# Scan layer: the sum over 16 states for both ten-step segments in one pass of 160-column matmuls

## The edit

Per block, the sum over states is one pass over both segments (16 matmuls of 160 columns for each of the two channel groups) instead of one pass per segment (80 columns each). The pass of block n stands where the sum of its second segment stood, between the two norm matmuls of block n + 1; the sum of the first segment at the end of a block's program is gone. The semaphore of the sum counts one per block instead of two. The last block had this form already, as a function of its own, and now uses the common one.

```diff
-        mm_y = steps("mm_y", 2)
+        mm_y = steps("mm_y", 1)
...
-                    mm_y.before(act, blk, RING, 2)
+                    mm_y.before(act, blk, RING, 1)
...
-            def outputs(blk, j, seg):
+            def outputs(blk, j):
 
                 if not there(blk):
                     return
-                hc_ready.need(pe, blk, seg + 1)
-                if seg == 0 and from_(blk, 1):
+                hc_ready.need(pe, blk, 2)
+                if from_(blk, 1):
                     yg_ready.before(pe, blk, 1, 1)
-                s6 = state[:, j % 2, seg].rearrange("p (q b n) t -> p q n b t", q=K, b=B)
-                for q in range(K):
-                    to = bank[5][:, (q * 2 + seg) * B * SEG:(q * 2 + seg + 1) * B * SEG]
-                    for n in range(NS):
-                        pe.matmul(to, ident[:], s6[:, q, n, :, 0:SEG], start=(n == 0), stop=False)
-                    ins = pe.matmul(to, d_diag[:, q], xc[:, j, q, :, seg * SEG:(seg + 1) * SEG], start=False, stop=True)
-                mm_y.mark(ins)
-
-            def last_outputs(j):
-
-                hc_ready.need(pe, BLOCKS - 1, 2)
-                yg_ready.need(pe, BLOCKS - 2, 1)
                 s6 = state[:, j % 2].rearrange("p s (q b n) t -> p q n s b t", q=K, b=B)
                 for q in range(K):
                     to = bank[5][:, q * 2 * B * SEG:(q + 1) * 2 * B * SEG]
...
                     ins = pe.matmul(to, d_diag[:, q], xc[:, j, q, :, 0:BLK].rearrange("p b (s t) -> p s b t", s=2),
                                     start=False, stop=True)
                 mm_y.mark(ins)
+                mm_y.close()
...
                 if is_last(blk, 1):
                     norms(blk, 1)
-                outputs(blk - 1, (j - 1) % RING, 1)
+                outputs(blk - 1, (j - 1) % RING)
                 if not is_last(blk, 1) and not is_last(blk):
                     norms(blk, 1)
                 project(blk + 3)
                 project_out(blk - 1)
-                if not is_last(blk):
-                    outputs(blk, j, 0)
-                mm_y.n = mm_norm.n = 0
+                mm_norm.n = 0
...
-            last_outputs((BLOCKS - 1) % RING)
+            outputs(BLOCKS - 1, (BLOCKS - 1) % RING)
...
-                mm_y.need(dve, blk, 1 if is_last(blk) else 2)
+                mm_y.need(dve, blk, 1)
```

## What the kernel has to compute

```python
def step(h, inp):                       # h: batch x 256 x 16
    dA_t, dB_t, x_t, C_t, t = inp
    h = h * dA_t + dB_t * x_t[:, :, None]
    nrm = jnp.sqrt(jnp.sum(h * h, axis=(1, 2), keepdims=True))
    fac = jnp.minimum(20.0 / (nrm + 1e-08), 1.0)
    h = jnp.where(t % 10 == 0, h * fac, h)
    y = jnp.einsum('bdn,bn->bd', h, C_t) + D_param * x_t
    return (h, y)
...
x_out = x_ssm * (gate * jax.nn.sigmoid(gate)) @ W_out.T
```

## Baseline

| what | before |
|---|---|
| time, median of three | 5727.27 us |
| span of the profiled execution | 5737.1 us |
| TensorE busy | 4240.0 us (74%) |
| VectorE busy | 4150.7 us (72%) |
| ScalarE busy | 2807.1 us (49%) |
| GpSimd busy | 2173.8 us (38%) |
| identity matmuls, 80 columns (L1808) | 6528 rows, 834.3 us |
| scans (L1928) | 104, 626.6 us |

### One profiled run, no edit

One profiled execution on the slowest core, in us unless ns is written; L12 is line 12 of the kernel. 1 busy time (PEld: TensorE's weight loads), 2 busy tenths in 40 slices (PEclk: granted clock), 3 DMA queues, 4 the chain that ended last, 5 costly groups with the idle time before them and its releaser, 6 DMA issues. The chain is left out here.

```text
span 5737.1 us, 83736 instructions
## 1 busy us (share of the span) xinstructions
PE 4240.0 (74%) x27706; PEld 3360.8 (59%) x27706; DVE 4150.7 (72%) x7570; ACT 2807.1 (49%) x5996; POOL 2173.8 (38%) x1370
## 2 busy tenths in 40 slices
PE   7888847777777777787777437777777777774587
PEld 4554535555555665565555337776777777774355
DVE  4555466666565666667666559999999999995688
ACT  4444434444444444454444255666666666660122
POOL 2433443333333333333333124444444444442233
PEclk9898878899899998899988767788888787885788
DMA  0000010000000000000000122222222222222200
GB/s 21 7 15 15 4 47 3 10 3 11 3 11 3 4 9 3 10 3 10 3 6 3 39 90 77 76 76 76 76 76 76 76 78 75 76 95 73 69 22 22
DMA packets 170114, 207.98 MB, mean 36 GB/s; under 512 B 50783, under 2 KB 161738, under 8 KB 163083
## 3 DMA queue, kind: packets, MB, share of 16 engines
q1 hardware_dynamic: 169867, 204.61, 10.9%
HBM read 174.10 MB, written 26.30 MB: 35 GB/s over the span
## 5 line engine op out<-in xcount | busy, mean ns | idle before, releaser
L1808 PE MATMUL c_bank<-c_state,c_ident 128*128 128x80 f32 x6528 | 834.3, 290 | 0.0
L1808 PEld LDWEIGHTS c_bank<-c_state,c_ident 128*128 128x128 f32 x6528 | 817.1, 207 | 18.6 <-issue 18.6
L1928 DVE TENSOR_TENSOR_SCAN c_state<-c_decay,c_state 128x2816 f32<-128x2816 f32 x104 | 626.6, 6025 | 21.6 <-ACT c_decay L1713 5.9
L1659 POOL TENSOR_TENSOR c_state<-c_state,c_rep 128x1280 f32<-128x1280 f32 x208 | 625.1, 3025 | 6.8 <-DVE c_state L1928 6.8
L1655 POOL TENSOR_TENSOR c_norm<-c_ssum,c_half_pow 128x8 f32<-128x8 f32 x103 | 238.7, 2317 | 1018.5 <-DVE c_ssum L1922 1018.5
L1707 ACT ACTIVATE c_decay<-c_dt,c_a_scale 128x160 f32<-128x160 f32 x1664 | 538.2, 421 | 5.2
L976 PE MATMUL b_bank<-b_w_qkv,b_hT 128*128 x768 | 438.6, 721 | 38.4 <-issue 24.6
L837 POOL TENSOR_TENSOR b_rstd<-b_var,b_minus_half 128x4 f32<-128x4 f32 x32 | 32.2, 1006 | 1070.1 <-DVE b_var L1136 1070.1
L911 ACT ACTIVATE b_probs<-b_shifted_s 128x512 f32<-128x512 f32 x256 | 161.3, 630 | 548.4 <-DVE b_shifted_s L1226 548.4
L1916 DVE TENSOR_TENSOR c_state<-c_rep,c_dtx 128x1280 f32<-128x1280 f32 x208 | 410.6, 2016 | 10.4 <-DVE c_dtx L1902 7.9
L966 PE MATMUL b_bank<-b_ident,b_rot 128*128 128x128 f32 x1024 | 167.0, 316 | 285.5 <-DVE b_rot L1200 285.5
(11 more groups left out here) (336 smaller groups left out, 10983.2 us busy)
## 6 DMA issues: line engine op xcount, KB each, us to landing
c_rep<-scan_spread SPq DMA_DIRECT2D x52, 2560.0 KB, 8.8
c_xt<-after_attention SPq DMA_DIRECT2D x16, 512.0 KB, 4.1
scan_out<-c_rows SPq DMA_DIRECT2D x104, 40.0 KB
a_xt<-in_x SPq DMA_DIRECT2D x8, 512.0 KB, 4.8
after_mamba<-a_yo SPq DMA_DIRECT2D x8, 512.0 KB, 3.5
b_xt<-after_mamba SPq DMA_DIRECT2D x8, 512.0 KB, 5.4
after_attention<-b_last_rows SPq DMA_DIRECT2D x8, 512.0 KB, 3.5
scan_rows<-c_xn SPq DMA_DIRECT2D x8, 512.0 KB, 3.9
```

The source lines that it names most:

```text
L1659: ins = pool.tensor_tensor(h, h, rep[:, k, 1, :, seg], ALU.mult)
L1808: pe.matmul(to, ident[:], s6[:, q, n, :, 0:SEG], start=(n == 0), stop=False)
L1928: scan_ready.mark(dve.tensor_tensor_scan(h, decay[:, k, seg].rearrange("p r t -> p (r t)"), h, 0.0, ALU.mult, ALU.add))
```

## A guess before measuring

The prediction took VectorE to set the scan stage's pace, its own work nearly filling each block of about 34.5 us, while TensorE has gaps. Terms +10 - 5 - 13 = -8 us gave 5719 us, between 5700 and 5744.

## Timing with the edit

Faster: a run takes 0.64% less time than it did.

The changed kernel takes 5693.13 us (median of 4, 5689.21 to 5705.89) against 5729.44 us of the kernel before measured beside it (median of 4, 5722.13 to 5742.58): ratio 0.9936, 95% interval 0.9919 to 0.9952, so about 36 us or 0.64% less.

What follows compares the result with a forecast made beforehand.

Steps and rivals of the forecast that it cites:

- these 5.8 us: Identity matmuls of a block's sum: halved and twice as wide, about 9.8 us instead of 15.6 us, none on the steady path.
- a danger of the new order: Sum between the norm matmuls: ends at 14.0 us, about 16 if the clock starts low; the second may start at 16.8.
- The first norm matmul running cold: After TensorE's longer rest, in each block: 0.60 instead of 0.39 us, about +0.2 x 50 = +10 us.
- The second norm matmul running at the high clock: Second norm matmul of each block, now warm: gives back about 5 us.
- The last two blocks: VectorE's waits for norm matmuls queued behind the first segment's sum fall to about 0.7 us each: -3.7 - 9.1 = -13 us.
- The waits of 4.38 and 9.79 us: VectorE's waits in the last two blocks for norm matmuls behind the first segment's sum; each to become about 0.7 us.
- The wait of 5.32 us at the gating: Wait before the gating: left unchanged, as a wider pass starts at the same place.
- The prediction's strongest rival: Clock low through the sum: ends at 19.6 us, 2.8 late in 50 blocks, +140, about 5865 us; slower by over 0.5%: 0.11.

## Afterwards

### Why the prediction was wrong: five blocks in fifty were not like the block that was read

The main cause of the gain of 36 us (5729.44 to 5693.13 us): TensorE adds up the 16 states with passes of matmuls by the identity, and in the order before, the sum of a block's first segment stood right ahead of the first norm matmul, the short matmul on which VectorE's chain of scans hangs. At the high clock (2.4 GHz) that sum took 7.7 us and ended in most blocks 1.5 to 2.1 us before the norm matmul was wanted. In five blocks of the profiled execution it ran at the low clock (1.2 GHz) and took 14.4 us, and VectorE waited 5.5 to 6.7 us, 30.7 us together. The changed kernel has no sum in that place, and no such wait is over 0.7 us. Two runs show it from two sides. With the first segment's sum left out, the kernel took 5706.7 us against 5739.7 us. With everything left as it was and one spare matmul in the 2 us rest ahead of the output projection, so that the clock was high when the sum began, it took 5702.7 us against 5735.2 us.

Point by point:

- The step that failed put the cost of the old sum on VectorE's path at nothing: "None of these 5.8 us lies on the path in the steady blocks". It was read from one middle block, with TensorE 1.68 us early, and taken for all of them. The trace had the rest: the copies of the norm's sum waited 52.7 us in 49 blocks, the longest 6.7 us, where 49 waits of the 0.48 us of a usual block make 24 us. The other 29 us are the slow blocks but for 1 us.
- The forecast weighed the low clock only as a danger of the new order, at the start of the sum, and not as a cost that the old order already paid. In the new order the danger did not come true: the clock is low at the first norm matmul and through all or most of the projections (4.4 to 5.1 us from it to the sum), has risen at the latest within the first 160-column pass, and the sum ends 1.1 to 2.5 us before the second norm matmul is wanted.
- The first norm matmul running cold was forecast at +10 us. It came: 0.60 us instead of 0.39 us, and the waits for it in the first 50 blocks rose by 9.6 us (0.69 us each instead of 0.50 us, five usual waits put for those of the slow blocks).
- The second norm matmul running at the high clock was forecast at -5 us, without a working, and gave more: from the second segment's scan to the next block's first one it took 17.52 us instead of 17.83 us, about -15 us in 47 blocks. In the kernels in which this matmul stayed cold (sum left out, spare matmul) the distance stayed at 17.82 us. The 0.21 us of the matmul itself (0.39 instead of 0.60 us) makes 10 us of it. Most of the rest lies in every fourth block, where the distance fell from 17.69 to 17.10 us: there VectorE's two input products took 2.90 us instead of 5.39 us, and a step of the factor behind them 2.38 us instead of 0.17 us. Why only there was not taken apart.
- The last two blocks were forecast at -13 us and gave -11.5 us (58.0 us instead of 69.5 us over the last three distances from scan to scan). The waits of 4.38 and 9.79 us went, as forecast. The wait of 5.32 us at the gating, left as it was, became one of 11.19 us at the inputs of the last block, which need both segments' sum now. With the new form used for the last two blocks alone, the trace shows the same -11 us.

Sum in the profiled executions: -28.3 us from the slow blocks, +9.6, -14.6, -11.5, in all -44.8 of the 45.5 us between the first and the last scan. The medians differ by less, 36 us. That this comes from fewer slow blocks in the other runs is likely and not shown, as only the profiled executions can be counted: taking the other terms as they are leaves about 20 us for the slow blocks (an estimate), and another execution with the same order in these blocks had nine of them. The forecast of 5719 us was 26 us over the measured 5693 us, which by this estimate is 20 us of slow blocks (none forecast) and 10 us of the second norm matmul (-5 forecast, -14.6 measured), less small changes in the other terms.

The prediction's strongest rival was a sum that stays at the low clock and so ends 2.8 us too late for the second norm matmul in each of 50 blocks, 5865 us. Its first half was seen in no run in the steady blocks. Its second half, a late sum that delays every block, is real: with four passes of 80 columns in the new place, at the high clock, the second norm matmul was about 3 us late in each block and the kernel took 5894.6 us.

### What to carry to other kernels

Before a wait is called harmless from one iteration, multiply it by the iterations and compare with the total and the longest wait of the whole stage; here 49 x 0.48 us against 52.7 us showed the cost that the forecast missed. Where a short matmul on the critical path stands behind a long block of work on the same engine with little slack, look at the granted clock of that block in every iteration, since a factor of two there is worth more than the slack. A short rest of TensorE ahead of such a block can be filled with one useless matmul; here that gave 32 us where the reordering gave 36 us. With four smaller ones in the same place the kernel gained nothing clear (5730.2 us against 5739.7 us), so such a filler has to be measured.

### What the runs showed of the hardware

- In some stretches the clock stayed low though TensorE was busy throughout. In a slow block TensorE was busy 15.00 of 15.00 us with 80-column matmuls at 0.50; in the last blocks of the kernel with narrow passes in the new place four passes ran 29 us at the low clock. In seven other blocks of the kernel before it rose within a first 80-column pass (4.5 to 4.9 us instead of 3.7). In the changed kernel the sum of the block before the last also began at the low clock, at 5141.4, with passes of 160 columns, and the clock rose while the first of them ran, as these windows show:

```profile
5135.00:5145.00 10.00, 4.05 (x16) 4.05 (x16) 6.39 (x5) 0.00 (x0) 3.18 (x2) 0.50 0.00 0
5146.00:5153.00 7.00, 7.00 (x50) 6.95 (x49) 0.00 (x0) 0.00 (x0) 2.95 (x2) 1.00 0.00 0
```

  The Trainium skill, page "TensorE: Matmul & The Clock Gate", section "Part 1: The HAM clock gate", lets the clock depend on how busy TensorE has been recently, with 2.4 GHz after sustained work. The wide passes agree with it, and so do the seven blocks; the narrow passes that ran 15 us without a gap at 1.2 GHz don't, and there the measurement decides. What parts these blocks from the seven no run here shows.
- Where the clock falls changes between executions of the same order of work: five slow blocks in one, nine in another. In the execution with five, the rest ahead of the fall was 1.9 to 2.5 us, and rests of 2.3 to 2.7 us in other blocks left the clock high. The kernel before spread over 5704 to 5787 us in 19 runs on one chip; the changed one over 5689 to 5706 us in 4, too few to compare the spreads. The same section of the Trainium skill says that the clock's changes aren't tied to the kernel's start, so that the number of matmuls at the low clock varies between runs; five and nine slow blocks are what one would see by that, though no run here shows what the clock follows.
- Once high, the clock could serve the 80-column passes: at 1.00 they took 3.7 us each through whole blocks.
- With four small matmuls added to each block, VectorE waited 1.7 to 3.7 us for the first norm matmul at ten turns of the loop (0.5 us is usual), and the profile names no releaser for TensorE; with one larger matmul no such wait came.
